# A depthwise convolution on one core: the shifted copies of x laid out in one contiguous piece for each shift

## The chip, the core and the metric

The kernel runs on one core of one Trainium2 chip. The time is the device time of one execution in microseconds; the kernel before takes 2968.43 us, the median of three runs (2968.4 to 2969.72). The engines work side by side and meet at semaphores: TensorE (PE; PEld is its weight load) multiplies and writes PSUM, ScalarE (ACT), VectorE (DVE) and GpSimd (POOL) work element by element, and SyncE (SP) issues the DMAs.

## The reference

x has 16 images of 64 channels of 256 x 256, all in float32. Each channel is convolved with its own 7x7, 5x5 and 3x3 kernels, which are summed. The mean of each channel goes through two small layers to a gate, and a 64 x 64 channel mix of the gated result is added to x.

```python
xm = _dwconv(x, w7, b7, 3) + _dwconv(x, w5, b5, 2) + _dwconv(x, w3, b3, 1)
y = jnp.mean(xm, axis=(2, 3))
y = jax.nn.relu(y @ fc1_w.T + fc1_b)
y = jax.nn.sigmoid(y @ fc2_w.T + fc2_b)
x_se = xm * y[:, :, None, None]
out = jnp.einsum('nchw,oc->nohw', x_se, w1x1[:, :, 0, 0]) + b1x1[None, :, None, None]
return out + x
```

## The kernel before

The three kernels are added into one 7x7. A **step** t takes four channels of one image (NC = 4): 16 steps an image, 256 in all. Each channel fills 32 partitions, partition k holding its 8 rows from 8k. VectorE's 32 x 32 transposes (`x_in`, L414, L422) turn this into `xT`: **unit** u is a strip 8 columns wide that begins at column 8u - 3, group g is four of the eight rows, the 32 values of a 4 x 8 patch now lie on 32 partitions, and the free axis runs over the 32 row blocks k. 33 units cover a row; the first and the last come from `edges`, a small padded copy of the border columns that VectorE makes first (L407).

An output tile is 8 rows by 16 columns, 128 values on 128 partitions of PSUM, for the 32 x 16 tiles of a channel: 512 columns, one bank. Its input is 4 row groups (r = -1, 0, 1, 2) by 3 units (2j + s, shift s = 0, 1, 2), so 12 matmuls of 32 rows by 128 columns make it (`conv_slots`, L581). Operands are of the kind float32r; for accuracy x is split into a rounded `hi` (ScalarE, L329) and the remainder `lo` (GpSimd, L305), the tap tables likewise into `whi` (L337) and `wlo` (L313), and 12 matmuls each are made of whi x hi, wlo x hi and whi x lo: 36 **slots**, in each of which the four channels run side by side in the array's four groups of 32 rows.

`hi` and `lo` keep the order of `xT`, with a column of zeros behind each 32 row blocks (SL = 33), which stands for the row blocks outside the image. What a matmul streams (`windows`) is 16 runs of 32 values, 132 values apart, starting at value 66s, plus 0, 1, 32 or 33 by r. PSUM then holds (j, k), and the evacuations read it with a stride of 32 to write `Y`, the kept result: ScalarE channels 0 and 1 (L346, with the sum for the mean), VectorE channels 2 and 3 (L496), whose sums ScalarE makes from `Y` (L353).

From the second image on, a step also finishes one sixteenth (u = t - 16) of the image before: VectorE transposes `Y` to `zT` (`z_in`, L431), TensorE mixes the channels (`mix_quad`, L599, plain float32, from contiguous 512 values), VectorE adds the bias and x (`add`, L440). The convolution has then only one set of four PSUM banks, and a step's first matmul of a channel waits for the evacuation of that channel; in the first image two sets alternate and nothing is mixed. The first step of an image (`first_step`) has the matmuls of the mean and the gates between its slots (L613, L617, L622). The last image's mix stands alone at the end.

Each engine's order is written out by hand. `lo` of a step is written once `conv_done` shows the step before over, `hi` once `hi_used` does (after slot 23, the last that reads `hi`). SyncE loads x for step t + 3 when `x_in(t + 1)` is over, loads x again for the addition (`load_res`) and stores the result (`store_out`).

## Time and profile before

| | |
|---|---|
| median of the runs | 2968.43 us |
| profiled execution | 2965.29 us, span 2963.5 us |
| granted TensorE clock | 0.985 of full, over the span |
| DMA | 809.13 MB, 273 GB/s over the span |

A row of the page or of the trace names the line, the engine, what is written and read, the shapes, the count, the busy time, the mean time of one, and what ended the idle time before. Times are in us unless ns is said. Several TensorE matmuls are in flight at once, so one's duration is longer than its share of the time.

### The profile page before, as it was taken

How to read it: one execution, taken by the hardware profiler on the slowest of the kernel's cores; microseconds unless marked ns; L12 is line 12 of the kernel's file. 1: busy time of each engine (PE TensorE's matmuls, PEld its weight loads, DVE VectorE, ACT ScalarE, POOL GpSimd, SP SyncE). 2: the span in 40 equal slices, each digit the busy share in tenths (PEclk: the TensorE clock that was granted, in tenths of full speed). 3: DMA queues.
4: the chain of work that ended last, by engine and by line, in shares of the span. 5: the costliest groups of instructions: out<-in, count | busy, mean ns of one | idle time of the engine just before them, and what ended most of it. 6: DMA issues, size and time to landing. Idle time of an engine off the chain costs nothing.

```text
span 2963.5 us, 104414 instructions
## 1 busy us (share of the span) xinstructions
PE 2905.0 (98%) x45200; PEld 2057.9 (69%) x45200; DVE 2359.3 (80%) x4186; ACT 1388.2 (47%) x3106; POOL 1413.6 (48%) x1038
## 2 busy tenths in 40 slices
PE   7999999999999999999999999999999999999986
PEld 6977777777767777777777777777777777777741
DVE  5678888887878878888888888888788787887876
ACT  4555445444444454454454544544544444445420
POOL 4655455454454454454544544545445445455420
PEclk9999999999999999999999999999999999999976
DMA  4379999999999999999999999999999999999989
GB/s 141 122 219 286 277 285 286 279 283 280 285 282 278 286 280 281 280 286 283 280 286 277 284 285 277 285 278 283 283 283 283 281 284 279 283 283 281 282 238 326
DMA packets 122095, 809.13 MB, mean 273 GB/s; under 512 B 21568, under 2 KB 23616, under 8 KB 23616
## 3 DMA queue, kind: packets, MB, share of 16 engines
q1 hardware_dynamic: 121984, 808.05, 91.1%
q14 instruction: 91, 0.75, 0.1%
q8 instruction: 20, 0.33, 0.0%
HBM read 538.22 MB, written 269.75 MB: 273 GB/s over the span
## 4 chain that ended last, share of the span: by engine, by line
PE 95%; DMA 3%; SPq 1%; DVE 0%; ACT 0%; issue 0%; DVEq 0%; ACTq 0%
PE ps_conv L581 77%; PE ps_mix L599 15%; PE ps_mix L581 2%; DMA out_dram<-xres 1%; DMA out_dram<-xin 1%; DMA xin<-in_x_dram 0%; DMA box_scratch<-Y 0%; SPq L233 0%; DMA xres<-in_x_dram 0%; DVE xres L440 0%; SPq L249 0%; PE ps_mix L617 0%; SPq L240 0%; PE ps_mix L622 0%; PE ps_mix L613 0%
## 5 line engine op out<-in xcount | busy, mean ns | idle before, releaser
L305 POOL TENSOR_TENSOR lo<-xT,hi 128x1088 fp32r<-128x1088 f32 (+1 forms) x512 | 1149.6, 2272 | 503.8 <-PE ps_conv L581 488.1
L329 ACT ACTIVATE hi<-xT 128x1088 fp32r<-128x1088 f32 (+1 forms) x512 | 543.0, 1092 | 1234.0 <-DVE xT L422 1226.4
L581 PE MATMUL ps_conv<-hi,whi 32*128 32x512 f32 x11904 | 816.7, 418 | 6.8 <-ACT hi L329 5.7
L581 PEld LDWEIGHTS ps_conv<-hi,whi 32*128 32x128 f32 x11904 | 587.6, 186 | 308.4 <-ACT Y L346 193.5
L581 PE MATMUL ps_conv<-hi,wlo 32*128 32x512 f32 x11904 | 796.0, 408 | 0.0
L581 PE MATMUL ps_conv<-lo,whi 32*128 32x512 f32 x11904 | 791.0, 408 | 0.0
L581 PEld LDWEIGHTS ps_conv<-lo,whi 32*128 32x128 f32 x11904 | 620.7, 186 | 124.8
L440 DVE SCALAR_TENSOR_TENSOR xres<-ps_mix,ob,xres 128x1024 f32<-128x1024 f32 x496 | 614.0, 1280 | 116.8 <-PE ps_mix L599 106.3
L581 PEld LDWEIGHTS ps_conv<-hi,wlo 32*128 32x128 f32 x11904 | 611.4, 186 | 128.2
L313 POOL TENSOR_TENSOR wlo<-boxes,whi 128x160 fp32r<-128x160 f32 x512 | 259.9, 528 | 923.2 <-PE ps_conv L581 817.9
L496 DVE TENSOR_SCALAR Y<-ps_conv,cbias 128x512 f32<-128x512 f32 x496 | 349.8, 747 | 403.6 <-PE ps_conv L581 403.6
L414 DVE STREAM_TRANSPOSE xT<-xin 128x512 f32<-128x512 f32 (+1 forms) x1024 | 638.5, 662 | 0.0
L431 DVE STREAM_TRANSPOSE zT<-Y 128x512 f32<-128x512 f32 x992 | 617.2, 678 | 0.0
L599 PE MATMUL ps_mix<-zT,w 32*64 32x512 f32 x7936 | 508.9, 611 | 13.3 <-DVE xres L440 6.0
L346 ACT ACTIVATE Y<-ps_conv,cbias 128x512 f32<-128x512 f32 x496 | 353.9, 729 | 117.4 <-PE ps_conv L581 117.4
L353 ACT ACTIVATE Y<-Y 128x512 f32<-128x512 f32 x512 | 342.3, 681 | 0.0
L599 PEld LDWEIGHTS ps_mix<-zT,w 32*64 32x64 f32 x7936 | 150.0, 133 | 254.8 <-issue 223.6
L337 ACT ACTIVATE whi<-boxes 128x160 fp32r<-128x160 f32 x512 | 143.5, 334 | 0.0
L407 DVE COPY edges<-xin 128x40 f32<-128x40 f32 (+1 forms) x512 | 89.3, 218 | 22.7 <-issue 22.7
L353 ACT ACTIVATION_READ_ACCUMULATOR Y<-Y 128x1 f32 x512 | 102.3, 200 | 0.0
L346 ACT ACTIVATION_READ_ACCUMULATOR Y<-ps_conv,cbias 128x1 f32 x496 | 94.6, 191 | 0.0
L422 DVE STREAM_TRANSPOSE xT<-edges 128x64 f32<-128x64 f32 x512 | 84.2, 202 | 0.0
(67 smaller groups left out, 335.1 us busy)
## 6 DMA issues: line engine op xcount, KB each, us to landing
xin<-in_x_dram SPq DMA_DIRECT2D x256, 1024.0 KB, 5.2
xres<-in_x_dram SPq DMA_DIRECT2D x496, 512.0 KB, 7.3
out_dram<-xres SPq DMA_DIRECT2D x496, 512.0 KB, 5.7
xin<-in_x_dram SPq DMA_DIRECT2D x16, 512.0 KB, 8.9
out_dram<-xin SPq DMA_DIRECT2D x16, 512.0 KB, 9.2
box_scratch<-Y SPq DMA_DIRECT2D x1, 1280.0 KB, 8.1
boxes<-box_scratch SPq DMA_DIRECT2D x16, 80.0 KB, 1.9
Y<-in_L_conv_b_dram SPq DMA_DIRECT2D x3, 0.2 KB
```

Of the source, the lines that this page charges most:

```text
L305: nc.gpsimd.tensor_tensor(lo[:, G * a:G * z, 0:KW], xT[:, G * a:G * z], hi[:, G * a:G * z, 0:KW].bitcast(f32), ALU.subtract).then_inc(lo_d ...
L313: nc.gpsimd.tensor_tensor(put(wlo, TAB, 0), box(t % NQ), put(whi, 2 * TAB, t % 2 * TAB).bitcast(f32), ALU.subtract).then_inc(wlo_done, 1)
L329: nc.scalar.activation(hi[:, G * a:G * z, 0:KW], xT[:, G * a:G * z], ACT.Copy).then_inc(hi_done, 1)
L337: nc.scalar.activation(put(whi, 2 * TAB, t % 2 * TAB), box(t % NQ), ACT.Copy).then_inc(whi_done, 1)
L346: nc.scalar.activation(kept(ch, n % 2), bank(c, q % 2, n > 0).rearrange("p (j k) -> p k j", k=KW), ACT.Identity, bias=cbias[:, ch:ch + 1], ...
L353: nc.scalar.activation(kept(ch, n % 2), kept(ch, n % 2), ACT.Copy, accum_out=sums[:, ch:ch + 1]).then_inc(sum_done, 1)
L414: nc.vector.transpose(dst, src).then_inc(tin_done, 1)
L431: nc.vector.transpose(dst, src).then_inc(tz_done, 1)
L440: nc.vector.scalar_tensor_tensor(out=part, in0=ps_mix[:, 2 * i:2 * i + 2].rearrange("p t e -> p (t e)"), scalar=ob1[:, 0:1], in1=part, op0 ...
L496: nc.vector.tensor_scalar(kept(ch, n % 2), src, cbias[:, ch:ch + 1], None, ALU.add).then_inc(vec_evac, 1)
L581: last = mm(bank(c, par, mix), taps(w, c, par, r, s), windows(src, c, r, s), start=(k == 0), stop=(k == LAST))
L599: last = mm(ps_mix[C * b:C * b + C, r], w2[32 * r:32 * r + 32, h], z_part(alt, b, h)[32 * r:32 * r + 32], start=(h == 0), stop=(h == 1))
```

## The change

`hi` and `lo` become three copies each, one for each shift s. In a copy the 2 x 32 x 16 values lie in the order group, row block k, tile column j, so that a matmul streams one contiguous piece. The zero columns are gone: for r = -1 and r = 2 the matmul covers the 31 row blocks that exist, 496 columns instead of 512, and writes that part of the bank. PSUM holds (k, j), and the evacuations read it in order. ScalarE writes the three copies of `hi` from `xT`, GpSimd copies 0 and 1 of `lo` and the last column of copy 2, ScalarE the rest of copy 2 from copy 0 (`lo_copy`). The edge columns go from VectorE to ScalarE (`x_edges`). VectorE transposes the even units first, then the odd ones. The tap tables `whi` and `wlo` are three parts of one tile `tabs`, with shorter margins.

```diff
-    PARTS = ((0, 17), (17, 33))
-    SL = KW + 1
-    SUB = 20 * CW
+    SHIFTS = (0, 2, 1)
+    LOWER = (0, 1, 2)
+    SET = G * KW * JW
+    SUB = 15 * CW
...
-        xT = sb("xT", [P, U * G, KW])
-        hi = sb("hi", [P, U * G, SL], f32r)
-        lo = sb("lo", [P, U * G, SL], f32r)
+        xT = sb("xT", [P, G * U * KW])
+        hi = sb("hi", [P, 3, SET], f32r)
+        lo = sb("lo", [P, 3, SET], f32r)
...
+        def units(s):
+            return bass.AP(xT, s * KW, [[G * U * KW, P], [U * KW, G], [1, KW], [2 * KW, JW]])
+        def copy_of(tile, s):
+            return tile[:, s].rearrange("p (g k j) -> p g k j", g=G, j=JW)
+        def last_of(tile):
+            return copy_of(tile, 2)[:, :, :, JW - 1]
...
             def x_lo(t):
                 need(pool, conv_done, 4 * t)
-                for h, (a, z) in enumerate(PARTS):
-                    pool.wait_ge(hi_done, 2 * t + h + 1)
-                    nc.gpsimd.tensor_tensor(lo[:, G * a:G * z, 0:KW], xT[:, G * a:G * z],
-                                            hi[:, G * a:G * z, 0:KW].bitcast(f32), ALU.subtract
+                pool.wait_ge(hi_done, 3 * t + 1)
+                nc.gpsimd.tensor_tensor(copy_of(lo, 0), units(0), copy_of(hi, 0).bitcast(f32), ALU.subtract
+                                        ).then_inc(lo_done, 1)
+                pool.wait_ge(hi_done, 3 * t + 2)
+                nc.gpsimd.tensor_tensor(last_of(lo), xT[:, :].rearrange("p (g u k) -> p g u k", g=G, k=KW)[:, :, U - 1],
+                                        last_of(hi).bitcast(f32), ALU.subtract).then_inc(lo_done, 1)
+                pool.wait_ge(hi_done, 3 * t + 3)
+                nc.gpsimd.tensor_tensor(copy_of(lo, 1), units(1), copy_of(hi, 1).bitcast(f32), ALU.subtract
+                                        ).then_inc(lo_done, 1)
...
+            def x_edges(t):
+                act.wait_ge(x_loaded[t % 2], 16 * (t // 2) + 16)
+                need(act, tin_done, 6 * t - 2)
+                for e, to, at, size in ((0, PAD, 0, 8 - PAD), (1, 0, W - PAD, PAD)):
+                    nc.scalar.activation(edges[:, e, :, to:to + size], xin[:, t % 2, :, at:at + size], ACT.Copy
+                                         ).then_inc(edge_done, 1)
+            def x_hi(t, shifts):
                 need(act, hi_used, t)
-                for h, (a, z) in enumerate(PARTS):
-                    act.wait_ge(tin_done, 6 * t + 2 * h + 4)
-                    nc.scalar.activation(hi[:, G * a:G * z, 0:KW], xT[:, G * a:G * z], ACT.Copy
+                for s in shifts:
+                    act.wait_ge(tin_done, 6 * t + (6 if s == 1 else 4))
+                    nc.scalar.activation(copy_of(hi, s), units(s), ACT.Copy).then_inc(hi_done, 1)
...
+            def lo_copy(t):
+                need(act, conv_done, 4 * t)
+                act.wait_ge(lo_done, 3 * t + 1)
+                nc.scalar.activation(copy_of(lo, 2)[:, :, :, 0:JW - 1], copy_of(lo, 0).bitcast(f32)[:, :, :, 1:JW], ACT.Copy
+                                     ).then_inc(lo_copied, 1)
...
-            w_hi(0)
-            x_hi(0)
+            x_edges(0)
+            x_hi(0, SHIFTS)
+            x_edges(1)
+            w_hi(0)
+            lo_copy(0)
...
                     w_hi(t + 1)
-                    x_hi(t + 1)
+                    x_hi(t + 1, SHIFTS[:2])
                 evacuate(t)
+                if t + 1 < NT:
+                    x_hi(t + 1, SHIFTS[2:])
+                if t + 2 < NT:
+                    x_edges(t + 2)
+                sums_of_two(t)
+                if t + 1 < NT:
+                    lo_copy(t + 1)
...
-                need(dve, lo_done, 2 * t + h - 1)
-                a, z = PARTS[h]
...
+                need(dve, lo_done, 3 * t - 1 + h if t else 0)
+                u, count = (2, 15) if h == 0 else (1, 16)
...
-            units = [(r, s) for r in (0, 1, -1, 2) for s in range(3)]
-            slots = [(w, src, r, s) for w, src in ((whi, hi), (wlo, hi), (whi, lo)) for r, s in units]
+            slots = [(lower, hi, r, s) for lower in (False, True) for s in SHIFTS for r in (0, 1, -1, 2)]
+            slots += [(False, lo, r, s) for s in LOWER for r in (-1, 2, 0, 1)]
...
             def windows(src, c, r, s):
-                first = 2 * s * SL + (KW, 0, SL, 1)[r + 1]
-                return bass.AP(src, 32 * c * PER + first, [[PER, 32], [4 * SL, JW], [1, KW]])
+                a, n = {0: (0, RUN), 1: (RUN, RUN), -1: (RUN, INNER), 2: (JW, INNER)}[r]
+                return src[32 * c:32 * c + 32, s, a:a + n]
+            def outputs(c, par, mix, r):
+                to = bank(c, par, mix)
+                return to[:, JW:RUN] if r == -1 else to[:, 0:INNER] if r == 2 else to
```

ScalarE in a step of an even image in the middle of the run; the names are the tiles, numbers the shapes. Before:

```order
L337 ACTIVATE whi<-boxes 128x160
L337 ACTIVATE whi<-boxes 128x2x10x8
L329 ACTIVATE hi<-xT 128x34x32
L329 ACTIVATE hi<-xT 128x32x32
L346 ACTIVATE Y,sums<-ps_conv,cbias 128x32x16 x2
L353 ACTIVATE Y,sums<-Y 128x32x16 x2
```

After:

```order
L358 ACTIVATE tabs<-boxes 128x160
L358 ACTIVATE tabs<-boxes 128x2x10x8
L351 ACTIVATE hi<-xT 128x1024 x2
L367 ACTIVATE Y,sums<-ps_conv,cbias 128x512 x2
L351 ACTIVATE hi<-xT 128x1024
L343 ACTIVATE edges<-xin 128x8x5
L343 ACTIVATE edges<-xin 128x8x3
L384 ACTIVATE Y,sums<-Y 128x512 x2
L375 ACTIVATE lo<-lo 128x64x15
```

The rounding of x is three copies of 1024 instead of two of 1088 and 1024; the third stands behind the evacuations, and the edge columns and the copy of `lo` stand around the sums, which move back.

VectorE in the same step, from the evacuations on. Before:

```order
L496 TENSOR_SCALAR Y<-ps_conv,cbias 128x32x16 x2
L440 SCALAR_TENSOR_TENSOR xres<-ps_mix,ob,xres 128x1024 x2
L431 STREAM_TRANSPOSE zT<-Y 128x16x2x16 x4
L407 COPY edges<-xin 128x8x5
L407 COPY edges<-xin 128x8x3
L414 STREAM_TRANSPOSE xT<-xin 128x16x32 x2
L422 STREAM_TRANSPOSE xT<-edges 128x2x32 x2
L414 STREAM_TRANSPOSE xT<-xin 128x15x32 x2
```

After:

```order
L528 TENSOR_SCALAR Y<-ps_conv,cbias 128x512 x2
L472 SCALAR_TENSOR_TENSOR xres<-ps_mix,ob,xres 128x1024 x2
L447 STREAM_TRANSPOSE xT<-xin 128x15x32 x2
L454 STREAM_TRANSPOSE xT<-edges 128x2x32 x2
L463 STREAM_TRANSPOSE zT<-Y 128x16x2x16 x2
L447 STREAM_TRANSPOSE xT<-xin 128x16x32 x2
L463 STREAM_TRANSPOSE zT<-Y 128x16x2x16 x2
```

The copies to `edges` are gone, and the transposes of x stand ahead of and between those of `Y`, which they followed before.

TensorE in the same step, with its waits, from its first matmul to where the lower tables begin. Before:

```order
L581 MATMUL ps_conv<-hi,whi 128x512 [waits evac_done,whi_done,hi_done]
L581 MATMUL ps_conv<-hi,whi 128x512 [waits evac_done]
L581 MATMUL ps_conv<-hi,whi 128x512 [waits vec_evac] x2
L581 MATMUL ps_conv<-hi,whi 128x512 x44
L581 MATMUL ps_conv<-hi,wlo 128x512 [waits wlo_done]
L581 MATMUL ps_conv<-hi,wlo 128x512 x47
```

After (from the fifth matmul):

```order
L621 MATMUL ps_conv<-hi,tabs 128x512 x4
L621 MATMUL ps_conv<-hi,tabs 128x496 x8
L621 MATMUL ps_conv<-hi,tabs 128x512 [waits hi_done]
L621 MATMUL ps_conv<-hi,tabs 128x512 x7
L621 MATMUL ps_conv<-hi,tabs 128x496 x8
L621 MATMUL ps_conv<-hi,tabs 128x512 [waits hi_done]
L621 MATMUL ps_conv<-hi,tabs 128x512 x7
L621 MATMUL ps_conv<-hi,tabs 128x496 x8
L621 MATMUL ps_conv<-hi,tabs 128x512 [waits wlo_done]
```

Every shift now has a wait of its own, and half of the matmuls have 496 columns.

## Rows read from the trace of the kernel before

**Rows 1.** The page, part 1: busy time, share of the span, instructions.

```profile
PE 2905.0 (98%) x45200; PEld 2057.9 (69%) x45200; DVE 2359.3 (80%) x4186; ACT 1388.2 (47%) x3106; POOL 1413.6 (48%) x1038
```

**Rows 2.** The page, part 4: the last chain, by engine.

```profile
PE 95%; DMA 3%; SPq 1%; DVE 0%; ACT 0%; issue 0%; DVEq 0%; ACTq 0%
```

**Rows 3.** Timeline, TensorE, one step: start us, us, line, count, idle.

```profile
1499.42 3.27 PE L581 MATMUL ps_conv<-hi,whi 32*128 32x512 f32 x48
1502.51 3.17 PE L581 MATMUL ps_conv<-hi,wlo 32*128 32x512 f32 x48
1505.50 3.18 PE L581 MATMUL ps_conv<-lo,whi 32*128 32x512 f32 x48
1508.60 1.97 PE L599 MATMUL ps_mix<-zT,w 32*64 32x512 f32 x32
1510.51 2.76 PE L581 MATMUL ps_conv<-hi,whi 32*128 32x512 f32 x40
```

**Rows 4.** Timeline, TensorE, at four instants of the convolution.

```profile
1502.51 0.42 PE L581 MATMUL ps_conv<-hi,wlo 32*128 32x512 f32 x4
...
1502.74 0.45 PE L581 MATMUL ps_conv<-hi,wlo 32*128 32x512 f32 x4
...
1503.01 0.42 PE L581 MATMUL ps_conv<-hi,wlo 32*128 32x512 f32 x4
...
1503.24 0.44 PE L581 MATMUL ps_conv<-hi,wlo 32*128 32x512 f32 x4
```

**Rows 5.** Timeline, TensorE, at two instants of the channel mix.

```profile
1498.43 0.63 PE L599 MATMUL ps_mix<-zT,w 32*64 32x512 f32 x8
...
1498.86 0.63 PE L599 MATMUL ps_mix<-zT,w 32*64 32x512 f32 x8
```

**Rows 6.** Groups by shape, two copies and the table remainder: busy, mean ns.

```profile
L305 POOL TENSOR_TENSOR lo<-xT,hi 128x1024 fp32r<-128x1024 f32 x256 | 568.1, 2219 | 0.0
...
L329 ACT ACTIVATE hi<-xT 128x1024 fp32r<-128x1024 f32 x256 | 271.7, 1061 | 0.0
L313 POOL TENSOR_TENSOR wlo<-boxes,whi 128x160 fp32r<-128x160 f32 x512 | 259.9, 528 | 923.2 <-PE ps_conv L581 817.9 <-ACT whi L337 93.4 <-PE ps_mix L581 11.9
```

**Rows 7.** Timeline, ScalarE, the first evacuation of the step.

```profile
1497.69 0.75 ACT L346 ACTIVATE Y<-ps_conv,cbias 128x512 f32<-128x512 f32 x1 [0.46 <-PE ps_conv L581]
```

**Rows 8.** Timeline, GpSimd, the remainder of x.

```profile
1497.77 4.50 POOL L305 TENSOR_TENSOR lo<-xT,hi 128x1088 fp32r<-128x1088 f32 x2 [1.99 <-PE ps_conv L581]
```

**Rows 9.** Timeline, VectorE, the same step.

```profile
1499.60 2.48 DVE L440 SCALAR_TENSOR_TENSOR xres<-ps_mix,ob,xres 128x1024 f32<-128x1024 f32 x2 [0.42 <-PE ps_mix L599]
1502.00 2.49 DVE L431 STREAM_TRANSPOSE zT<-Y 128x512 f32<-128x512 f32 x4
1504.40 0.23 DVE L407 COPY edges<-xin 128x40 f32<-128x40 f32 x2
1504.54 1.30 DVE L414 STREAM_TRANSPOSE xT<-xin 128x512 f32<-128x512 f32 x2
...
1508.83 1.41 DVE L496 TENSOR_SCALAR Y<-ps_conv,cbias 128x512 f32<-128x512 f32 x2 [1.61 <-PE ps_conv L581]
```

**Rows 10.** Stretches: us, busy by engine, clock, DMA share, GB/s.

```profile
50.00:100.00 50.00, 50.00 (x808) 45.49 (x804) 33.25 (x54) 31.46 (x72) 30.76 (x23) 1.00 0.40 136
1500.00:1550.00 50.00, 50.00 (x800) 36.22 (x796) 41.76 (x74) 22.60 (x52) 24.31 (x18) 1.00 0.96 281
2900.00:2950.00 50.00, 37.07 (x264) 9.67 (x264) 39.87 (x49) 0.00 (x0) 0.00 (x0) 0.64 1.00 340
```

**Rows 11.** Timeline, TensorE, the first step of an image.

```profile
1420.51 1.76 PE L581 MATMUL ps_conv<-hi,whi 32*128 32x512 f32 x24
1422.20 0.28 PE L613 MATMUL ps_mix<-ones,sums 128*64 128x1 f32 x2
...
1432.94 0.50 PE L581 MATMUL ps_conv<-hi,whi 32*128 32x512 f32 x4
```

**Rows 12.** Timeline, TensorE, the first matmuls of the convolution.

```profile
22.96 4.94 PE L581 MATMUL ps_conv<-hi,whi 32*128 32x512 f32 x48 [5.74 <-ACT hi L329]
```

More of the change, by code:

```diff
@@ L145, in conv_se_kernel @@
         lo_done = sem("lo_done")
+        lo_copied = sem("lo_copied")
         whi_done = sem("whi_done")
@@ L198, in kept, with middle, sides @@
                            [[YN, P], [1024 if odd else 32, KW], [2, JW]])
-        def middle(tab, size, off):
-            return bass.AP(tab, off + 2 * SUB + 5 * CW, [[size, P], [1, BOX]])
-        def sides(tab, size, off):
-            return bass.AP(tab, off + 5 * CW + CW // 2, [[size, P], [SUB - CW // 2, 2], [CW, BR], [1, CW // 2]])
+        def middle(off):
+            return bass.AP(tabs, off + 2 * SUB + 5 * CW, [[TABS, P], [1, BOX]])
+        def sides(off):
+            return bass.AP(tabs, off + 5 * CW + CW // 2, [[TABS, P], [SUB - CW // 2, 2], [CW, BR], [1, CW // 2]])
         def box_all(q):
@@ L336, in w_hi @@
                 for put, box in ((middle, box_all), (sides, box_halves)):
-                    nc.scalar.activation(put(whi, 2 * TAB, t % 2 * TAB), box(t % NQ), ACT.Copy).then_inc(whi_done, 1)
+                    nc.scalar.activation(put(t % 2 * TAB), box(t % NQ), ACT.Copy).then_inc(whi_done, 1)
             def evacuate(t):
@@ L505, in _ @@
                     gate_head(t // NQ)
-                elif u >= 0:
-                    for h in range(2):
+                for h in range(2):
+                    if t + 1 < NT:
+                        x_in(t + 1, h)
+                    if u >= 0 and not head:
                         for b in range(2):
                             z_in(u, b, h, None)
-                if t + 1 < NT:
-                    x_in(t + 1, 0)
-                    x_in(t + 1, 1)
                 if head:
@@ L580, in conv_slots @@
                             need(pe, vec_evac, 2 * t - 3 + c if mix else 2 * t - 5 + c)
-                        last = mm(bank(c, par, mix), taps(w, c, par, r, s), windows(src, c, r, s),
+                        last = mm(outputs(c, par, mix, r), taps(lower, c, par, r, s), windows(src, c, r, s),
                                   start=(k == 0), stop=(k == LAST))
```

68 lines of the change are left out of this document (29 added, 39 removed).

## The prediction

> **What bounds the kernel now.** I read the busy shares first: TensorE is at work for 98% of the span, VectorE for 80%, ScalarE and GpSimd for less than half [rows 1]. The chain that ended last is 95% TensorE [rows 2], so in the steps nothing else is late. A step in the middle of the run lasts 1510.51 - 1499.42 = 11.09 us: 36 slots of convolution, 9.18 us, and 1.91 us of channel mix before the next convolution begins [rows 3]. Twelve slots take 1505.50 - 1502.51 = 2.99 us, 0.249 us each. At the granted clock of 1.00 [rows 10], 2.4 GHz, 512 columns are 0.213 us, so 0.036 us of each slot is something else than columns.
>
> What, two narrower looks tell. Four slots in a row begin at 1502.51, 1502.74, 1503.01 and 1503.24 [rows 4]: 0.23, 0.27 and 0.23 us apart. They do the same work and differ in where their 16 runs of 32 values start: at value 0, at 66 (264 bytes, no multiple of 16) and at 132 (528 bytes, a multiple of 16). So how the stream is read sets at least part of the pace. The channel mix streams 512 contiguous values of the same width: eight matmuls on four separate parts of the array, two on each, begin 0.43 us after the eight before [rows 5], 0.215 us for one. That is the columns' own time.
>
> By the Trainium skill (SBUF — State Buffer, Specifications) SBUF is read in lines of 16 bytes, needs two hits a line for full bandwidth, and a crossing costs. A run off a multiple of 16 bytes touches nine lines instead of eight; the 0.27 against 0.23 us agree. The same rule speaks against the change on the other engines, since the new copies read `xT` at a distance of 256 bytes, one value a line; that is a rival below.
>
> **TensorE.** The number of matmuls and weight loads stays. A slot of 512 columns I put at 0.215 us, one of 496 at 0.215 x 496/512 = 0.208, each being half of the 36: 0.2115 on average. The step loses 36 x (0.249 - 0.2115) = 1.35 us. The bounds: 0.213 from the clock below, and 0.235 above, today's pace with good starts [rows 4], if contiguity and fewer columns gave nothing more. I take 0.2115, because the mix shows contiguous streams at full pace with weights loaded for every matmul. Against it: its weights are 64 columns wide, those of the convolution 128. For the added waits (each shift of `hi`, three places in `lo`) I put down 0.05 us, between 0, if all are met in time, and 0.1. The step comes to 11.09 - 1.30 = 9.79 us, and every other engine must now fit in that. I count from the start of the mix, at 1508.60 - 11.09 = 1497.51 [rows 3].
>
> **VectorE.** Of its 11.09 us it waits 1.61 before the evacuations and 0.42 for the mix [rows 9]. The copies to `edges` leave; they held it from 1504.40 to 1504.54, 0.14 us. The rest moves but stays: its loop needs 11.09 - 1.61 - 0.14 = 9.34 us, 0.45 under the new step. Its evacuations read PSUM in order instead of at a stride; I give that nothing. New order: the two additions end at 1499.60 + 2.48, 4.5 us after the mix begins; the even units and the edges until 6.0; two transposes of `Y` until 7.2; the odd units from 7.2 on until 8.5; two more until 9.7; and the evacuation is due at 9.79 + 0.25.
>
> **GpSimd.** `lo` starts 0.25 us into the mix [rows 8] and costs 2.22 us for 1024 values [rows 6]. Two of these and the 64 values of the last column, put at 0.3 (the 160 of a table take 0.53 [rows 6]), end at 5.0. Three things wait: `x_in` for the even units at 4.5 (copy 0 and last column done at 2.8), for the odd ones at 7.2 (done at 5.0), and TensorE's slots 24 and 28, at 2.0 + 24 x 0.2115 = 7.1 and 7.9. All are met. No row shows GpSimd reading one value in 256 bytes. Below stands 2.22, above 1024 x 528/160 = 3.38 us, the dearest rate of its rows [rows 6]; then copy 1 ends at 7.5 and costs VectorE 0.3, within its margin. I take 2.22.
>
> By the Trainium skill (GPSIMD Engine Reference, Performance pitfalls for Q7 kernels) a read with a step over 8 bytes costs 2.9 cycles a value instead of 1.9. As an estimate that makes 3.1 to 3.4 us of a copy, which by the order above would still be hidden, with almost nothing left; no row here shows it.
>
> **ScalarE.** It is busy 1388.2/256 = 5.42 us a step [rows 1]. It gains a third copy of `hi` and loses 64 values, 1.00 us at 1.061 for 1024 [rows 6]; the copy of 960 values of `lo`, 0.99; and the edges, 0.3 (VectorE's two took 0.23 [rows 9]): 7.7 us. The place that counts is between `hi_used`, after slot 24, and the evacuations: two copies, then two evacuations of 0.75 at most [rows 7], on which the next convolution waits. From one start of the convolution to the next this path is 5.2 + 2h + 1.5 us with a copy of h: 8.8 us at h = 1.06. It has no part until h = 1.55. The third copy ends 2.6 us into the mix, and slot 8 needs it at 3.7; `lo_copy` ends near 5.3, slot 32 needs it at 8.8. For h the bounds are 1.06 and 1.50, two evacuations of 512 values which are read with a stride of 128 bytes [rows 7]; farther off stands GpSimd's 2.22. I take 1.06, since this evacuation, strided, costs little over half of it.
>
> **The other places.** The first image has no mix: 808 matmuls in 50 us [rows 10] are 8.91 us a step. TensorE could do 7.6, ScalarE 7.7 to 7.8, so 1.1 us each in 15 steps, 16 us. The first step of each later image (15 of them) lasts 1432.94 - 1420.51 = 12.43 us; its first sum matmul stands at 1422.20, 1.7 us after the start [rows 11], and needs ScalarE's sums, which now come behind the third copy and the edges, 1.4 us later than today and past slot 6. The delay of 1.3 us eats the gain: nothing there. The convolution begins at 22.96 behind the rounding of x [rows 12], which now precedes the tables' arrival: 3 us less. The last image's mix alone is untouched.
>
> **Sum.** The 225 other steps with a mix give 225 x 1.30 = 292, and 16 and 3: 2965 - 311 = 2654 us for the profiled execution. That execution (2965.29) lies 3 us under the median of the runs, so I predict 2657 us, 10.5% less.
>
> **The rivals.** *DMA becomes the bound.* A step moves 281 GB/s x 11.09 us = 3.12 MB with the queues 96% busy [rows 10]. If a packet's time is fixed, 281/0.96 = 293 GB/s are the limit and the step is 10.65 us. Against it, the tail moves 340 GB/s, which makes 9.2 us, and so does the first image's 136 at a share of 0.40 [rows 10]. With 10.2 us, between them, the saving is 200 + 16 + 3: 2749 us; at 10.65 it is 2850.
>
> *The slot is bound by something beside the stream*, such as loading 128-column weights, and stays at 0.235. The step loses 36 x 0.014 = 0.50 us, 113 + 8 + 3 in all: 2844 us. For it, no slot in rows 4 is shorter; against it, the slots there change with the start, the weight load does not.
>
> *ScalarE's copies take twice as long*, as one value a line could make them. At h = 1.9 its path is 5.2 + 3.8 + 1.5 = 10.5 us, the saving 225 x 0.59 = 133, and the first image loses 15 x 1.3 = 20 with ScalarE busy for 10.2 us: 2852 us. At h = 2.2 nothing is left of the gain. This is the skill's rule on lines (SBUF — State Buffer) at its hardest; it gives no figure.
>
> *GpSimd is late, and the kernel slower.* If its strided copy takes 4.4 us, twice today's, copy 1 of `lo` ends 9.6 us into the mix. The odd units (1.3) and two transposes (1.25) follow, the evacuation starts at 12.1, and the step is 11.85. That is 225 x 0.76 = 171 us more, 21 more in the first image, where GpSimd would need 10.4 a step: 3160 us. It costs nothing under 3.4 us a copy and decides against the change from 4.0.
>
> **Chances.** Forecast 0.56, with 2625 to 2690 as its own range (0.210 to 0.215 a slot, waits of 0 to 0.15). DMA 0.17, slot 0.10, ScalarE 0.07, GpSimd 0.10. Faster than by 0.2%, about what a measurement of this kernel can tell: 0.88, as ScalarE's case at its far end holds 0.02 for no change; slower 0.10. The range of 2620 to 2850 leaves out GpSimd's case, half of ScalarE's and a few hundredths at both ends.
>
> **What would show it.** Right: twelve slots of `hi` in 2.54 us instead of 2.99; in the middle of the run a step near 9.8 us; TensorE still at 97% or more; ScalarE's strided copy near 1.06 us; VectorE waiting 0.3 us or more before its evacuations; over 315 GB/s. Slots all at 0.235: the second rival. Short slots with TensorE waiting at its first matmul for ScalarE's or VectorE's evacuations: the third or the fourth, told apart by the mean of the copies; waiting on x or on the stores, with the queues' share at 1: the first. A sum matmul that does not wait in an image's first step would make the forecast 20 us too high.

## The result, and the profile after

The changed kernel takes 3156.02 us (median of 4 runs, 3154.63 to 3167.55), the kernel before on the same chip 2968.41 us. The ratio on record is 1.0645, with a 95% interval of 1.0632 to 1.0658 (the two medians alone give 1.063): 6.5% slower, where I had forecast 10.5% faster. The time lies outside the range of 2620 to 2850 us as well.

Busy shares and the chain that ended last, of the kernel after; they answer to [rows 1, 2].

```profile
PE 2934.6 (93%) x45200; PEld 2077.0 (66%) x45200; DVE 2320.3 (73%) x3671; ACT 2647.6 (84%) x4130; POOL 1858.0 (59%) x1294
...
PE 47%; ACT 36%; issue 11%; DMA 3%; DVE 1%; SPq 1%; ACTq 0%; POOL 0%; DVEq 0%; POOLq 0%
```

TensorE has gone from 98% to 93%, ScalarE from 47% to 84%, and the chain, 95% TensorE before, is now 36% ScalarE. The bound has moved. One step in the middle of the run, TensorE's timeline after (start, us long, line, form, count, and in brackets idle time and what ended it); it answers to [rows 3]:

```profile
1499.17 1.97 PE L639 MATMUL ps_mix<-zT,w 32*64 32x512 f32 x32
1501.38 0.50 PE L621 MATMUL ps_conv<-hi,tabs 32*128 32x512 f32 x1 [0.23 <-ACT Y L367]
1502.06 5.92 PE L621 MATMUL ps_conv<-hi,tabs 32*128 32x512 f32 x95 [0.18 <-ACT Y L367]
1507.81 2.90 PE L621 MATMUL ps_conv<-lo,tabs 32*128 32x496 f32 x48
1510.64 1.97 PE L639 MATMUL ps_mix<-zT,w 32*64 32x512 f32 x32
1512.85 0.50 PE L621 MATMUL ps_conv<-hi,tabs 32*128 32x512 f32 x1 [0.24 <-ACT Y L367]
```

From convolution to convolution it is 1512.85 - 1501.38 = 11.47 us, against 11.09 before. The array stops where it did not in [rows 3]: 0.23 us ahead of the convolution's first matmul and 0.18 ahead of its second, each for one of ScalarE's evacuations, and once more inside the row of 95, at slot 8, for the third copy of `hi`. Against the run with copies in time, shown below, the mix and the convolution's start lie 0.31 us further apart (2.21 against 1.90), the first two slots take 0.46 us more, and slots 7 and 8 0.36 more. What ScalarE does in the same step:

```profile
1501.91 2.07 ACT L351 ACTIVATE hi<-xT 128x1024 fp32r<-128x1024 f32 x1
...
1508.03 4.09 ACT L351 ACTIVATE hi<-xT 128x1024 fp32r<-128x1024 f32 x2 [1.13 <-PE ps_conv L621]
1512.03 0.69 ACT L367 ACTIVATE Y<-ps_conv,cbias 128x512 f32<-128x512 f32 x1
```

The two copies that wait for `hi_used` take 4.00 us from start to start of what follows; only then come the evacuations, and the convolution begins 0.82 us after the first of them starts. Groups of the page after, by line: busy, mean ns of one, idle before and its releaser. They answer to [rows 6, 9].

```profile
L351 ACT ACTIVATE hi<-xT 128x1024 fp32r<-128x1024 f32 x768 | 1568.3, 2075 | 286.5 <-PE ps_conv L621 263.2
...
L314 POOL TENSOR_TENSOR lo<-xT,hi 128x1024 fp32r<-128x1024 f32 x256 | 738.5, 2885 | 434.9 <-PE ps_conv L621 421.1
L321 POOL TENSOR_TENSOR lo<-xT,hi 128x1024 fp32r<-128x1024 f32 x256 | 769.6, 3006 | 362.6 <-ACT hi L351 362.6
L447 DVE STREAM_TRANSPOSE xT<-xin 128x480 f32<-128x480 f32 (+1 forms) x1024 | 647.2, 670 | 249.2 <-POOL lo L321 213.1
```

A copy of `hi` takes 2.08 us, not 1.06. GpSimd's copies of `lo` take 2.89 and 3.01 us against 2.22. VectorE's transposes have their old length, but wait for GpSimd's second copy.

Where the stream is contiguous it is faster, by TensorE at four instants after, to be set beside [rows 4]:

```profile
1504.61 0.62 PE L621 MATMUL ps_conv<-hi,tabs 32*128 32x496 f32 x8
...
1504.84 0.63 PE L621 MATMUL ps_conv<-hi,tabs 32*128 32x496 f32 x8
...
1505.06 0.63 PE L621 MATMUL ps_conv<-hi,tabs 32*128 32x512 f32 x8
...
1505.29 0.63 PE L621 MATMUL ps_conv<-hi,tabs 32*128 32x512 f32 x8
```

The slots are 0.23, 0.22 and 0.23 us apart; before there was a 0.27 among them. Over the steps with a mix the distance from slot to slot is 0.225 us on average at 496 columns and 0.231 at 512, against 0.249 (the slots with a stop left out). Four stretches after (us, busy by engine, TensorE's granted clock, DMA share, GB/s), to be set beside [rows 10]:

```profile
50.00:100.00 50.00, 40.04 (x596) 32.78 (x592) 17.87 (x33) 41.65 (x67) 30.08 (x21) 0.91 0.26 91
1500.00:1550.00 50.00, 46.36 (x712) 32.78 (x704) 35.90 (x60) 40.75 (x67) 28.34 (x20) 0.97 0.86 240
2900.00:2950.00 50.00, 48.37 (x784) 35.17 (x780) 38.70 (x61) 44.45 (x69) 31.06 (x23) 1.00 0.98 273
1540.30:1543.50 3.20, 3.20 (x35) 2.25 (x33) 0.82 (x2) 0.44 (x1) 1.00 (x1) 0.61 0.96 269
```

The first image moved from 136 to 91 GB/s, the middle of the run from 281 to 240, and the chain above holds 3% DMA: the transfers are not what bounds the kernel, although their share is 0.98 in the third stretch. The last stretch lies in the step shown below it.

A step of the first image, which has no mix, TensorE after:

```profile
117.31 1.10 PE L621 MATMUL ps_conv<-hi,tabs 32*128 32x512 f32 x16
118.85 1.19 PE L621 MATMUL ps_conv<-hi,tabs 32*128 32x512 f32 x16 [0.44 <-ACT hi L351]
122.08 3.93 PE L621 MATMUL ps_conv<-hi,tabs 32*128 32x512 f32 x64 [2.04 <-ACT hi L351]
...
128.56 1.10 PE L621 MATMUL ps_mix<-hi,tabs 32*128 32x512 f32 x16
```

It lasts 128.56 - 117.31 = 11.25 us. TensorE stands 0.44 us at slot 4 and 2.04 at slot 8: the copies of this step's `hi` are not there. The first step of a later image, TensorE after, beside [rows 11]:

```profile
1536.43 1.66 PE L621 MATMUL ps_conv<-hi,tabs 32*128 32x512 f32 x23 [0.18 <-ACT Y L367]
1540.10 0.27 PE L653 MATMUL ps_mix<-ones,sums 128*64 128x1 f32 x2 [2.02 <-ACT Y L384]
1540.30 3.17 PE L621 MATMUL ps_conv<-hi,tabs 32*128 32x496 f32 x32
1543.41 0.58 PE L657 MATMUL ps_mix<-mean,fc1T 64*128 64x1 f32 x2
...
1552.25 0.50 PE L621 MATMUL ps_conv<-hi,tabs 32*128 32x512 f32 x1 [0.47 <-ACT Y L367]
```

The sum matmul waits 2.02 us for ScalarE's sums. And behind that wait the 32 matmuls which follow take 1543.41 - 1540.30 = 3.11 us, 0.39 a slot, where eight slots otherwise take 1.8. The granted clock is 0.61 in that stretch, between its two levels of 1.2 and 2.4 GHz: after the pause TensorE is granted the lower level for most of it. From 1535.75, the first matmul of this step, to 1552.25 it is 16.50 us; before it was 12.43.

The profiled executions' spans differ by 202.3 us. From the starts of the convolutions in both traces: 224 steps with a mix 82.1 (11.08 to 11.45 on average), the 15 first steps of an image 65.6 (12.47 to 16.84), the first image 49.9, the tail behind the last convolution's start 8.0, the start -3.3.

### The profile page after: what moved, and what is told of

Read it like the earlier page. It is cut to its first block, busy times and chain, and to the rows that moved or that the text cites. A ratio compares the mean times of both kernels' runs of the same rounds, so it can differ in the third digit from the quotient of the medians.

```text
span 3165.8 us, 106445 instructions
## 1 busy us (share of the span) xinstructions
PE 2934.6 (93%) x45200; PEld 2077.0 (66%) x45200; DVE 2320.3 (73%) x3671; ACT 2647.6 (84%) x4130; POOL 1858.0 (59%) x1294
## 4 chain that ended last, share of the span: by engine, by line
PE 47%; ACT 36%; issue 11%; DMA 3%; DVE 1%; SPq 1%; ACTq 0%; POOL 0%; DVEq 0%; POOLq 0%
PE ps_conv L621 46%; ACT hi L351 23%; ACT Y L367 12%; PE ps_mix L621 1%; DMA out_dram<-xres 1%; DMA out_dram<-xin 1%; ACT Y L384 1%; DVE zT L463 0%; DMA xin<-in_x_dram 0%; DMA box_scratch<-Y 0%; DVE xT L447 0%; DMA xres<-in_x_dram 0%; PE ps_mix L657 0%; SPq L243 0%; ACT edges L343 0%
## 5 line engine op out<-in xcount | busy, mean ns | idle before, releaser
L351 ACT ACTIVATE hi<-xT 128x1024 fp32r<-128x1024 f32 x768 | 1568.3, 2075 | 286.5 <-PE ps_conv L621 263.2
L621 PE MATMUL ps_conv<-hi,tabs 32*128 32x496 f32 (+1 forms) x23808 | 1631.7, 403 | 121.6 <-ACT Y L367 101.3
L621 PEld LDWEIGHTS ps_conv<-hi,tabs 32*128 32x128 f32 x23808 | 1211.9, 187 | 630.0 <-ACT Y L367 383.9
L314 POOL TENSOR_TENSOR lo<-xT,hi 128x1024 fp32r<-128x1024 f32 x256 | 738.5, 2885 | 434.9 <-PE ps_conv L621 421.1
L321 POOL TENSOR_TENSOR lo<-xT,hi 128x1024 fp32r<-128x1024 f32 x256 | 769.6, 3006 | 362.6 <-ACT hi L351 362.6
L447 DVE STREAM_TRANSPOSE xT<-xin 128x480 f32<-128x480 f32 (+1 forms) x1024 | 647.2, 670 | 249.2 <-POOL lo L321 213.1
L621 PE MATMUL ps_conv<-lo,tabs 32*128 32x496 f32 (+1 forms) x11904 | 729.3, 386 | 0.0
L621 PEld LDWEIGHTS ps_conv<-lo,tabs 32*128 32x128 f32 x11904 | 624.6, 183 | 54.5
L328 POOL TENSOR_TENSOR tabs<-boxes,tabs 128x160 fp32r<-128x160 f32 x512 | 262.7, 535 | 382.2 <-PE ps_conv L621 250.4
L375 ACT ACTIVATE lo<-lo 128x960 fp32r<-128x960 f32 x256 | 259.0, 1012 | 4.0 <-POOL lo L314 4.0
L358 ACT ACTIVATE tabs<-boxes 128x160 fp32r<-128x160 f32 x512 | 143.3, 335 | 3.1 <-DMA boxes<-box_scratch 3.1
## 6 DMA issues: line engine op xcount, KB each, us to landing
xin<-in_x_dram SPq DMA_DIRECT2D x16, 512.0 KB, 10.5
```

The costliest lines, as they stand in the source:

```text
L314: nc.gpsimd.tensor_tensor(copy_of(lo, 0), units(0), copy_of(hi, 0).bitcast(f32), ALU.subtract).then_inc(lo_done, 1)
L321: nc.gpsimd.tensor_tensor(copy_of(lo, 1), units(1), copy_of(hi, 1).bitcast(f32), ALU.subtract).then_inc(lo_done, 1)
L328: nc.gpsimd.tensor_tensor(put(2 * TAB), box(t % NQ), put(t % 2 * TAB).bitcast(f32), ALU.subtract).then_inc(wlo_done, 1)
L351: nc.scalar.activation(copy_of(hi, s), units(s), ACT.Copy).then_inc(hi_done, 1)
L447: nc.vector.transpose(dst, src).then_inc(tin_done, 1)
L621: last = mm(outputs(c, par, mix, r), taps(lower, c, par, r, s), windows(src, c, r, s), start=(k == 0), stop=(k == LAST))
```

## The experiments

The theory was that ScalarE's copies bound the kernel because each reads one value, 4 bytes, in 256, and costs double. The rivals were that the number and the places of ScalarE's instructions do it, that GpSimd's slower copies do it (VectorE waits 213 us for them), and, for what TensorE's slot is still above its columns, loading the weights or the place where a stream starts. All ratios are against the kernel before on the same chip, in which it took 2964 to 2966 us. A single run has no interval.

**ScalarE reads in order** (and in a second kernel GpSimd too). The order of the values in `hi`, in the second also in `lo`, is then wrong; work and dependencies are those of the kernel after.

```
+def units_in_order(s): return bass.AP(xT, s*KW, [[G*U*KW, P], [U*KW, G], [2*KW, JW], [1, KW]])
+def flat(tile, s): return tile[:, s].rearrange("p (g j k) -> p g j k", g=G, j=JW)
...
-    nc.scalar.activation(copy_of(hi, s), units(s), ACT.Copy)
+    nc.scalar.activation(flat(hi, s), units_in_order(s), ACT.Copy)
```

> As the run before, but only ScalarE reads in order; GpSimd keeps its read of one value in 256 bytes (2.9 to 3.0 us a copy). Values in the wrong order. Theory A: within 20 us of the run before, since copy 1 of lo would end about 6.5 us into the mix and the odd units are due at 7.2. Theory C: at least 60 us over the run before, with VectorE waiting for GpSimd before the odd units.

> ScalarE and GpSimd read the same units of xT as in the changed kernel, but in the order in which they lie (runs of 32 values), and write them in that order, so the copies hold the values in the wrong order (the output is not the reference's); all sizes, waits and matmuls stay. Theory A, the read of one value in 256 bytes doubles ScalarE's copies and that alone made the kernel slower: the copy falls from 2.07 to about 1.06 us, the middle step from 11.45 to 36 x 0.227 + 2.0 = 10.2 us, the first image's step from 12.1 to about 8.3, the time to 2780 us (2740 to 2820). Theory B, the place and number of ScalarE's instructions is the cause and not the read: the copy shrinks but the time stays over 2970 us. Theory C, GpSimd's late remainder is what holds VectorE: told apart by the next run.

Measured: 2798.7 us with ScalarE alone, 2806.24 with both. Groups by shape (busy, mean ns), ScalarE alone in order:

```profile
L361 ACT ACTIVATE hi<-xT 128x1024 fp32r<-128x1024 f32 x768 | 785.3, 1054 | 516.9 <-PE ps_conv L631 408.7 <-DVE xT L457 94.7 <-PE ps_mix L631 9.3
L331 POOL TENSOR_TENSOR lo<-xT,hi 128x1024 fp32r<-128x1024 f32 x256 | 768.3, 3001 | 0.0
```

Its TensorE, one step:

```profile
1500.49 5.76 PE L631 MATMUL ps_conv<-hi,tabs 32*128 32x512 f32 x96
...
1508.90 1.97 PE L649 MATMUL ps_mix<-zT,w 32*64 32x512 f32 x32
1510.80 1.44 PE L631 MATMUL ps_conv<-hi,tabs 32*128 32x512 f32 x20
```

ScalarE's copy is back at 1054 ns, GpSimd's are as slow as in the kernel after (2.95 and 3.00 us), and the stalls are gone: the step is 1510.80 - 1500.49 = 10.31 us. Speeding up GpSimd too, to 2383 and 2426 ns, gains nothing. Number and places of the instructions are those of the kernel after, so they are not the cause either. ScalarE's slow copies cost 357 us (3156 against 2799), more than the 188 by which the change was slower; GpSimd's cost nothing: VectorE's wait for the second of them falls from 213 to 22 us when `hi` comes in time. Both times are as the first theory had them.

**The stride on the writing side.** ScalarE and GpSimd read in order and write each value 64 bytes from the one before; the result is the reference's.

```
+def turned(tile, s): return tile[:, s].rearrange("p (g k j) -> p g j k", g=G, j=JW)
...
-    nc.scalar.activation(copy_of(hi, s), units(s), ACT.Copy)
+    nc.scalar.activation(turned(hi, s), units_in_order(s), ACT.Copy)
```

> Nothing left out: ScalarE and GpSimd read xT in runs of 32 values and write each value 64 bytes from the last, into the same contiguous copies. If only the read side pays for a line for each value: copies of 1.06 us, and the time of plain_both, about 2780 us, faster than the kernel before by 6%. If a write to a new line each time costs like a read: copies near 2.07 us and the time of the changed kernel, 3156 us. Between them, by h in 5.4 + 2h + 1.5: 1.5 us a copy would still leave 10.3 us a step.

ScalarE's copies by shape (busy, mean ns), and by the timeline the two that wait for `hi_used`, with what follows:

```profile
L361 ACT ACTIVATE hi<-xT 128x1024 fp32r<-128x1024 f32 x768 | 1503.0, 2024 | 310.5 <-PE ps_conv L631 292.3 <-PE ps_mix L631 14.7 <-DVE xT L464 3.5
...
1505.37 3.83 ACT L361 ACTIVATE hi<-xT 128x1024 fp32r<-128x1024 f32 x2 [1.25 <-PE ps_conv L631]
1508.96 0.74 ACT L377 ACTIVATE Y<-ps_conv,cbias 128x512 f32<-128x512 f32 x1
```

Measured 3043.55 us, ratio 1.0256 [1.0233, 1.0279]. Turning the copy round does not help: one that writes one value in 64 bytes lasts 2024 ns where one that reads one in 256 lasts 2075. Neither expectation is met; the time lies between them. The step is 11.07 us on average against 11.45, and the timeline shows why: the two copies follow each other more closely, 1508.96 - 1505.37 = 3.59 us for both against 4.00 (over all steps 1.84 us from the start of one to the start of the next, against 2.02, and 0.97 with copies in order). That is 0.34 of the 0.38 us.

**Two values at a time.** ScalarE reads pairs, 8 bytes in 256, and writes in one piece; two instructions a copy, the order of the values is wrong.

```
-    nc.scalar.activation(copy_of(hi, s), units(s), ACT.Copy)
+    nc.scalar.activation(flat_pairs(hi, s, 0), units_in_pairs(s, 0), ACT.Copy)
+    nc.scalar.activation(flat_pairs(hi, s, 1), units_in_pairs(s, 1), ACT.Copy)
```

> The changed kernel with ScalarE's copies read two neighbouring values (8 bytes) at a time, pairs 256 bytes apart, and written in a row; each copy is two instructions of 512 values. The values stand in the wrong order. If two values of a line are enough, as the Trainium skill has it (SBUF — State Buffer, Specifications): 2 x 0.62 = 1.25 us a copy, the middle step near 10.4 us and the time about 2830 us. If each jump costs whatever it brings: half the jumps, so 0.5 ns a value, 2 x 0.88 = 1.75 us a copy, the step near 10.8 us.

The first of the two instructions, by shape:

```profile
L358 ACT ACTIVATE hi<-xT 128x512 fp32r<-128x512 f32 x768 | 514.5, 670 | 482.0 <-PE ps_conv L629 362.5 <-DVE xT L455 106.1 <-PE ps_mix L629 9.2
```

Measured 2808.22 us. 512 values in 670 ns, as for any 512 values of ScalarE (its pass over `Y` takes 690), where one value a piece would be about 1040; the time is near the 2830 expected. The cost is not the distance but the lone value. That is the rule of the Trainium skill (SBUF — State Buffer, Specifications), lines of 16 bytes that want two hits each: this run agrees with it. The page has no figure for the miss; here it is (2075 - 1055)/1024 = 1.0 ns a value on ScalarE.

**Which part of the path?** The copy for s = 2, the second of the two ahead of the evacuations, is made from the first by a shift of one unit, plus the last unit; the first, and the one behind the evacuations, stay slow. The result is the reference's.

```
+    if s == 2:
+        act.wait_ge(hi_done, 3 * t + 1)
+        nc.scalar.activation(last_of(hi), last_unit(), ACT.Copy)
+        nc.scalar.activation(copy_of(hi, 2)[..., 0:JW-1], copy_of(hi, 0).bitcast(f32)[..., 1:JW], ACT.Copy)
```

> Nothing left out. Copy 2 of hi is made from copy 0 (15 of 16 columns, in runs) and the last unit (64 values), not read from xT at a distance: 1.0 + 0.3 instead of 2.07 us. Tests the path as the bound: from one convolution's start to the next it is 5.4 (24 slots) + the two copies + 1.5 (two evacuations), 11.45 us now. With 2.07 + 1.3 it is 10.7 us, and the time 3156 - 225 x 0.75 - 15 x 0.8 = 2975 us (2950 to 3010). If ScalarE's place in the chain were not the bound, the time would not move by more than 20 us.

The copies of `hi` by shape: copies 0 and 1, the shift, the last unit.

```profile
L360 ACT ACTIVATE hi<-xT 128x1024 fp32r<-128x1024 f32 x512 | 1086.0, 2121 | 278.1 <-PE ps_conv L630 260.4 <-PE ps_mix L630 15.3 <-DVE xT L463 2.3
...
L357 ACT ACTIVATE hi<-hi 128x960 fp32r<-128x960 f32 x256 | 253.7, 991 | 0.0
...
L356 ACT ACTIVATE hi<-xT 128x64 fp32r<-128x64 f32 x256 | 80.5, 314 | 24.1 <-ACT hi L360 0.8
```

And TensorE from the mix to the next convolution:

```profile
1507.44 1.97 PE L648 MATMUL ps_mix<-zT,w 32*64 32x512 f32 x32
1509.34 3.04 PE L630 MATMUL ps_conv<-hi,tabs 32*128 32x512 f32 x40
```

Measured 2990.17 us, 1.0087 [1.0068, 1.0106], within the 2950 to 3010 expected, with a step of 10.85 us on average. With 0.7 us less between `hi_used` and the evacuations the stops at the convolution's start are all but gone: it follows the mix by 1.90 us, as with copies in order, and its first two slots take 0.09 us more than there. So that stretch was the bound, and it is no longer. The half microsecond that is left over the 10.34 of copies in order is the copy behind the evacuations: slots 7 and 8 still take 0.41 us more, a wait at slot 8 for a copy of 2.1 us. Both places count, and mending one leaves the other.

**Columns, or weights?** Both engines in order, and every slot but a bank's first streams 384 columns instead of 512 or 496; part of the convolution is left out.

```
-    a, n = {0: (0, RUN), 1: (RUN, RUN), -1: (RUN, INNER), 2: (JW, INNER)}[r]
+    a = {0: 0, 1: RUN, -1: RUN, 2: JW}[r]; n = RUN if first else 384
```

> plain_both with 384 columns in every matmul of the convolution but the first of each channel (which keeps 512), so a quarter of the output is left out. Tells what sets the slot of 0.227 us. Theory W, the chain of weight loads (a load of 0.183 us begins when the slot's matmul begins, and the next matmul begins 0.04 us after its end): slots stay at 0.220 to 0.230 us and the time within 30 us of plain_both. Theory S, the columns plus a fixed part: 0.160 + 0.017 = 0.177 us a slot, the convolution 1.8 us shorter and the time down to where VectorE's 9.3 us a step hold it, about 2600 us.

TensorE at three instants:

```profile
1504.36 0.67 PE L632 MATMUL ps_conv<-hi,tabs 32*128 32x384 f32 x7
...
1504.65 0.56 PE L632 MATMUL ps_conv<-hi,tabs 32*128 32x384 f32 x6
...
1504.82 0.56 PE L632 MATMUL ps_conv<-hi,tabs 32*128 32x384 f32 x8
```

Measured 2657.74 us. The slots are 0.175 us apart on average: 384 columns at 2.4 GHz are 0.160, so 0.015 us is left, and over 512 columns (0.213) and 496 (0.207) it is 0.018 in the kernels with full columns. If loading 128-column weights were the bound the slot would not have become shorter. It is a nearly fixed toll a slot. The Trainium skill (TensorE: Matmul & The Clock Gate) has about 4 ns for each part of the array that is packed beside the first (Measured speedup vs the span model), here three, and 2.5 ns a matmul (Back-to-back issue gap); an estimate from the page is 14.5 ns, near the 15 of this run and 3 under the 18 of the full columns. The page states the first for one pack and not for a stream of them, so this is a likeness and no proof. The channel mix, 0.43 us for eight [rows 5], does not show such a toll. Why the two differ was not tried.

The run tells a second thing; of its waits (engine, line, what it waited for, us in total, times, longest):

```profile
DVE xres L482 <- DMA xres<-in_x_dram: 244.7, 222, 5.7
```

The step is still 9.80 us on average, where 10.34 less the 1.8 us that the slots now save would be 8.5; the 2600 us expected was not reached. The last chain of this run is 70% DMA (out of `xres`, whose next load VectorE waits for), at 305 GB/s on average. A forecast of 9.79 us a step stood on ground where the transfers begin to count.

**Where a stream starts.** ScalarE in order again, and the streams of r = 0, -1 and 2 start one value later; those of r = 1 are the control. The values streamed are wrong ones.

```
-    a, n = {0: (0, RUN), 1: (RUN, RUN), -1: (RUN, INNER), 2: (JW, INNER)}[r]
+    a, n = {0: (1, RUN), 1: (RUN, RUN), -1: (RUN+1, INNER), 2: (JW+1, INNER)}[r]
```

> The run in which ScalarE alone reads in order (2799 us), with the streams of r = 0, -1 and 2 beginning one value (4 bytes) later, so that they read shifted values; those of r = 1 stay at a multiple of 16 bytes. Tells whether the start's offset costs anything where a stream is one contiguous piece. If what costs is one more 16-byte line for each run, one line in 128 here: no slot changes by more than 2 ns, time within 5 us. If the start's offset itself slows a stream: the slots of r = 0 grow from 0.229 to about 0.245 us, the others likewise, 27 of 36 slots, 100 us in all.

Measured 2830.55 us, 32 more than with the starts in place; the traces put 23 of it into the steps with a mix and 5 into the last image's mix alone, which the edit does not touch. In those steps it is 234.1 ns from slot to slot on average instead of 230.6, and the control's slots have grown by 4 ns like the others, by 3 to 5. Neither expectation is met. Whether the streams off a 16-byte line pay and the slots beside them show it, or all pay, is open; it is small either way.

**The runs of 32, padded.** The kernel before with a distance of 36 values instead of 33 from unit to unit, so that every run of r = 0 and 1 starts on a multiple of 16 bytes. The result is the reference's.

```
-    SL = KW + 1
+    SL = KW + 4
-    first = 2 * s * SL + (KW, 0, SL, 1)[r + 1]
+    first = 2 * s * SL + (SL - 1, 0, SL, 1)[r + 1]
```

> Nothing left out: the kernel before with 36 values for each unit and group instead of 33 (four zeros behind 32 values), so that the runs of r = 0 and r = 1 begin at a multiple of 16 bytes for every shift; those of r = -1 and r = 2 begin 12 and 4 bytes off. If only the start's offset within 16 bytes sets what a slot costs beyond its columns: half of the slots at 0.236 us, those with 4 bytes at 0.250 and with 12 at 0.256, 0.2445 on average instead of 0.2495, the step 0.18 us shorter and the time 1.5% under the kernel before, 2920 us. If not: no change (2965).

TensorE, the last twelve slots of a step and the mix:

```profile
1508.57 3.11 PE L581 MATMUL ps_conv<-lo,whi 32*128 32x512 f32 x48
1511.61 1.97 PE L599 MATMUL ps_mix<-zT,w 32*64 32x512 f32 x32
```

Measured 2925.24 us, 0.9869 [0.9852, 0.9885]. The last twelve slots take 1511.61 - 1508.57 = 3.04 us here against 3.10 [rows 3]; where all starts are aligned the usual slot is 0.240 to 0.242 us, elsewhere 0.246 to 0.252. So the 16 runs of a stream cost a part by their starts (0.249 to 0.241) and a part by being runs (0.241 to about 0.231). Two lines of the code bring 1.3%, near the 1.5 expected.

**The turn made by VectorE.** The transposes that write `xT` lay the units of one parity side by side, each value 64 or 68 bytes from the one before; the copies of `hi` and `lo` then read runs of 16 values. The result is the reference's.

```
-    dst = bass.AP(xT, (g*U + u)*KW, [[G*U*KW, P], [2*KW, count], [1, KW]])
+    dst = (bass.AP(xT, g*17*KW + 1, [[G*U*KW, P], [1, count], [17, KW]]) if h == 0 else
+           bass.AP(xT, ODD + g*16*KW, [[G*U*KW, P], [1, count], [JW, KW]]))
```

> Nothing left out. VectorE's transposes of x write each value 64 or 68 bytes from the last, so that xT holds the 16 or 17 units of a parity side by side for each row block; ScalarE and GpSimd then read it in runs of 16. Theory V (the price of a new line for each value belongs to ScalarE and GpSimd; VectorE, slower a value, hides it): the four large transposes stay at 0.64 to 0.70 us, ScalarE's copy falls to about 1.06, the middle step is 10.3 us as in the run that read in order, and the time 2800 us, 5.6% faster than the kernel before. Theory G (every engine pays about 1 ns a value): 1984 values cost VectorE 2.0 us more, its loop needs 9.3 + 2.0 = 11.3 us, and the time is 2990 to 3050 us.

By shape, a copy of `hi`, one of `lo` and a transpose:

```profile
L355 ACT ACTIVATE hi<-xT 128x1024 fp32r<-128x1024 f32 x768 | 787.1, 1057 | 541.0 <-PE ps_conv L626 517.5 <-DVE xT L459 14.3 <-PE ps_mix L626 9.2
...
L318 POOL TENSOR_TENSOR lo<-xT,hi 128x1024 fp32r<-128x1024 f32 x256 | 564.0, 2203 | 429.6 <-PE ps_conv L626 415.8 <-PE ps_mix L626 13.7
...
L452 DVE STREAM_TRANSPOSE xT<-xin 128x512 f32<-128x512 f32 x512 | 511.1, 1078 | 1.7
```

Measured 2873.94 us, 0.9694 [0.9678, 0.971]. The lone values are now VectorE's: its transpose of 512 goes from 670 to 1078 ns, 0.8 ns a value, but of four a step, where ScalarE had three times 1024 values. Neither theory is met: VectorE does pay, which the first denied, and it stays hidden in the steps with a mix, which the second denied; they are 10.42 us. The first step of an image is still 16.28 us on average. TensorE waits 1.02 us at the sum matmul and then, longer, for the mix weights that VectorE scales, by the timeline of one such step:

```profile
700.10 3.40 PE L644 MATMUL ps_mix<-zT,w 32*64 32x512 f32 x32 [2.57 <-DVE w L521]
```

**A version that beats both.** As before, and: in the first image all three copies of `hi` ahead of the evacuations; in an image's last step ScalarE makes the sums before the third copy; VectorE scales an image's mix weights between the two halves of x.

```
-    x_hi(t + 1, SHIFTS[:2])
+    x_hi(t + 1, SHIFTS if t + 1 < NQ else SHIFTS[:2])
 evacuate(t)
+if last: sums_of_two(t)
-if t + 1 < NT:
+if NQ <= t + 1 < NT:
     x_hi(t + 1, SHIFTS[2:])
```

> Nothing left out. The kernel with VectorE's strided transposes, and three changes of order: in the first image ScalarE makes all three copies of hi ahead of the evacuations (there TensorE waited 0.68 us a step at slot 8 for the third); in an image's last step it makes the two sums ahead of the third copy (TensorE waited 1.6 us for them in the next step); VectorE scales the mix weights between the two halves of x_in and not behind them, where GpSimd held one of them for 2.2 us. The steps in the middle stay at 10.4 us. If these waits are what the ends of the images cost: 15 x 0.7 = 10 us, 15 x 1.3 = 20 and 15 x 1.4 = 20 less, 2874 - 50 = 2825 us (2810 to 2850). Rival: each wait is replaced by the next one behind it (slot 8 of the next image's first step waits for the third copy, the mix for the transposes), and less than 20 us come off.

Its busy shares and chain:

```profile
PE 2733.7 (98%) x45200; PEld 2195.4 (79%) x45200; DVE 2611.4 (94%) x3671; ACT 1890.9 (68%) x4130; POOL 1554.3 (56%) x1294
...
PE 95%; DMA 3%; DVE 1%; SPq 0%; issue 0%; ACT 0%; DVEq 0%
```

Its TensorE, from one convolution to the next:

```profile
1457.17 5.95 PE L630 MATMUL ps_conv<-hi,tabs 32*128 32x512 f32 x96
...
1467.72 5.76 PE L630 MATMUL ps_conv<-hi,tabs 32*128 32x512 f32 x96
```

Measured 2790.67 us (5 runs), 0.9405 [0.9392, 0.9418]: 6% under the kernel before, 11.6% under the change as made. TensorE is at 98% again and 95% of the chain. The step is 1467.72 - 1457.17 = 10.55 us here, 10.42 on average. The first steps of an image fell from 16.28 to 11.88 us, and the first image from 149.8 to 134.1 us for its 16 steps. That is more than expected (2825 us, 2810 to 2850): the 15 first steps alone gave 66 us, where 40 had been put down. How the three changes share it was not tried one by one.

## Why the prediction was wrong, point by point

**ScalarE: the step that failed.** "For h the bounds are 1.06 and 1.50 ... I take 1.06, since this evacuation, strided, costs little over half of it." The evacuation reads PSUM; the copy reads SBUF. I took the price of a stride from another memory, and both bounds came from there. h was 2.08 us. The path that the prediction wrote down, 5.2 + 2h + 1.5, gives 10.9 us with it, 1.1 above the forecast's 9.79 but still 0.2 under the 11.09 of the kernel before: by its own sum nearly all of the gain is gone, and the other terms, next, make it a loss. Measured, ScalarE in order gives 1.05 and 2798.7 us, so this one value decides the sign.

**The third rival had the mechanism, and was too small.** It put h at 1.9 and the time at 2852 us, and said that at 2.2 the gain is gone. Three things were missing. The path's first term, 5.2 us to `hi_used`, supposed a convolution without stops and slots of 0.2115; measured it is 1508.03 - 1501.38 = 6.65 us, since 24 slots take 0.5 us more and the late evacuations and the third copy stop the convolution inside (0.46 and 0.36 us). The middle term was 4.00 and the last 0.82, not 1.5, as the convolution begins behind the first evacuation and stops for the second inside; in all 11.47. The third copy was taken to be in time on the ground of h = 1.06 only; the run with a shifted copy shows it as a bound of its own, 0.41 us a step. And the first image and the first steps of an image were not followed with a slow copy.

**TensorE's slot: a term mis-sized.** 0.2115 us was forecast, 0.228 came, a toll of 0.018 us on the columns that the mix's rows did not show. They could not show it well: the eight matmuls of [rows 5] begin within 0.05 us of one another, and the next eight 0.43 us later, so the row prices eight together. They are also plain float32, 64 columns wide and on two halves of the array's columns; the prediction named the width alone. With ScalarE in order 36 slots take 1508.90 - 1500.49 = 8.41 us instead of 9.18: 0.77 us a step, not 1.35. This alone would have made the forecast 225 x 0.52 = 117 us too low: 2657 + 117 = 2774, and with nothing gained in the first image 18 us more, 2792, against 2799 measured. The bounds, 0.213 and 0.235, held the slot; the second rival (2844) was nearer to it than the forecast. The contiguous stream does what it was to do: a good half of its gain is real.

**VectorE's loop.** Its instructions had the lengths forecast, and its wait for GpSimd, 0.81 us before the odd units in the step above, came because the step's `hi` was late. With copies in order that wait is nearly gone (22 us in all against 213).

**GpSimd.** Taken at 2.22 us, within bounds of 3.38; measured 2.89 and 3.01. The estimate of 3.1 to 3.4 us from the Trainium skill (GPSIMD Engine Reference, Performance pitfalls for Q7 kernels) was nearer than my value, and above what came: the copies took 30 to 35% more than the 2.22 us before, not half. Of that the strided read itself is 24%, by the two runs that differ in it alone (2948 and 3001 ns against 2383 and 2426). That it would be hidden was right, if ScalarE is fast: 2806 and 2799 us with and without it.

**DMA** was no bound in any kernel that streams all its columns, at 240 to 294 GB/s in the middle of the run. It became one in the kernel with 384 columns, near the step that I had forecast.

**The first image** was to be 16 us shorter and came 50 longer: on this path the copies, the evacuations and the third copy stand one behind the other between slot 24 and slot 8, and I had only summed ScalarE's work, 7.7 us. Even with copies in order nothing is gained there (148.9 us for the 16 steps, 146.5 before); the order of the copies was what mattered, as the last kernel's 134.1 shows.

**The first steps of an image**: "The delay of 1.3 us eats the gain: nothing there." Right with copies in order (12.66 us against 12.47). With slow ones the wait grew to 2.0 us, and the lower clock behind it took 1.3 us more from the eight slots shown; with the steps' other stops it came to 4.4 us a step.

**The start**, -3 us: right, the first matmul stands at 19.64 instead of 22.96.

Left open: whether a start off the line slows its own stream or all, what makes the mix's matmuls free of the toll, and why copies that write with a stride follow one another more closely than copies that read with one.

## What to carry to other kernels

Price a strided access by a row with the same engine, the same memory and the same number of neighbouring values; where there is none, the range ends at twice the time, not at the nearest row. When a transfer of layout has to be paid somewhere, let the engine pay it that touches each value once and is off the path, or move two values together. And when a path has a term like "two copies, then two evacuations", write the sum again with the rivals' values before giving the forecast its chance: here the doubling of one term, in the formula that stood there, took away nearly all of the gain, and the third rival's chance of 0.07 did not show it.
